# Filler rows that name different nodes, one joint product in the node stage, one-hots per tile, table rows stored one step later

## What was changed

Four things change. Filler rows now carry node numbers that differ from partition to partition. In the node stage ahead of the edge MLP, three float32 products per block (source weights, a one-row product for the bias, target weights) become one of 256 columns; the bias is laid down first for two blocks at a time, as a bfloat16 product with a three-row split of the bias, prepared at the start. The one-hots of the edge MLP are made by four operations of one tile each. In the two node stages that write a table, SP stores the table rows of step g in its step g + 3 and no longer in g + 2. The loads, waits and the loop helper are fitted to that.

```diff
@@ run_steps
-            for s in range(unroll):
-                step(s, s, 0)
-            with eng.Fori(1, steps // unroll) as i:
+            first = max(1, -(-lag // unroll))
+            for s in range(first * unroll):
+                step(s, s % unroll, s // unroll)
+            with eng.Fori(first, steps // unroll) as i:
@@ weight_loads
-            (b2c[:, :], t["L2_gnn_b"].rearrange("(o f) -> o f", o=1)),
+            (b2c[:, :], t["L2_gnn_b"].partition_broadcast(P)),
@@ node_sp
-                    if kind != 4:
-                        sp.wait_ge(n.pev, g + (n.done + 1))
...
-                        sp.dma_start(blocks_of(tab, g), row).then_inc(n.tab[kk], 16)
-            run_steps(sp, NSTEPS, 2, 2, step)
+                g, (kk, _) = s - 3, back(k, u, 3, 2)
+                if kind != 4 and live(g, NSTEPS):
+                    sp.wait_ge(n.pev, g + (n.done + 1))
...
+                    sp.dma_start(blocks_of(tab, g), row).then_inc(n.tab[kk], 16)
+            run_steps(sp, NSTEPS, 2, 3, step)
@@ gpsimd
             pool.memset(fill_a[:, :, D:D + 1], -1.0).then_inc(s_fillsrc, 1)
             pool.memset(fill_b[:, :, H3:H3 + 1], -1.0).then_inc(s_fillsrc, 1)
+            pool.iota(fill_i[:, :, D + 1], pattern=[[1, FILL_A]], base=0, channel_multiplier=FILL_A).then_inc(s_fillsrc, 1)
+            pool.iota(fill_b[:, :, H3 + 1], pattern=[[1, FILL_B]], base=0, channel_multiplier=0, allow_small_or_imprecise_dtypes=True).then_inc(s_fillsrc, 1)
+            pool.iota(fill_b[:, :, H3 + 2], pattern=[[0, FILL_B]], base=0, channel_multiplier=1, allow_small_or_imprecise_dtypes=True).then_inc(s_fillsrc, 1)
@@ node_pe
                             if kind == 2:
                                 at = j * 2 * D
-                                pe.matmul(res[:, at:at + D], lhsT=feat, rhs=wc[:, 0, :], start=True, stop=False)
-                                pe.matmul(res[:, at:at + D], lhsT=ones[0:1, :], rhs=b2c[:, :], start=False, stop=True)
-                                m = pe.matmul(res[:, at + D:at + 2 * D], lhsT=feat, rhs=wc[:, 1, :], start=True, stop=True)
+                                if j % 2 == 0:
+                                    w = min(2, BSTEP - j)
+                                    pe.matmul(res[:, at:at + w * 2 * D].rearrange("p (b f) -> p b f", f=2 * D)[:, :, 0:D], lhsT=ones_h[:, :],
+                                              rhs=bias2[:, :].unsqueeze(1).to_broadcast([P, w, D]), start=True, stop=False, skip_group_check=True)
+                                m = pe.matmul(res[:, at:at + 2 * D], lhsT=feat, rhs=wc_flat[:, 0:2 * D], start=False, stop=True, skip_group_check=True)
@@ vector, once at the start (the split of the bias into three bfloat16 rows)
+            c(dve.tensor_copy(part2[0], b2c[:, :]))
...
+            dve.scalar_tensor_tensor(out=bias2[:, :], in0=part2[2], scalar=bias_sel[:, 2:3], in1=part2[0], op0=ALU.mult, op1=ALU.add).then_inc(own.bias, 1)
@@ vector, mlp
-                    plain_onehot(p, kk, pst[:, kk, :, 0:1], onehot)
+                    for j in range(G):
+                        ins = dve.tensor_scalar(onehot[:, kk % 4, j], iota[:, :], pst[:, kk, j, 0:1], None, ALU.is_equal)
+                    ins.then_inc(p.oh, 1)
```

More of the change, by code:

```diff
@@ L314, in gnn_program @@
         wc = sb("wc", [P, 3, D])
-        b2c = sb("b2c", [1, D])
+        b2c = sb("b2c", [P, D])
+        bias2 = sb("bias2", [P, D], BF16)
+        wc_flat = wc[:, :, :].rearrange("p n f -> p (n f)")
         gamma2 = sb("gamma2", [P, D])
@@ L398, in gnn_program @@
         fill_a = take((FILL_A, EROW))
+        fill_i = fill_a.bitcast(I32)
         fill_b = take((FILL_B, ROW_B), BF16)
+        assert P * FILL_A <= N and FILL_B * P <= N
         row_of = take((NB, P), BF16)
@@ L617, in step @@
                         sp.dma_start(blocks_of(to, g), xnew[:, kk]).then_inc(n.st[kk], 16)
-                    if kind != 4:
-                        sp.wait_ge(n.pev, g + (n.done + 1))
[L620 to L623, removed]
-                        sp.dma_start(blocks_of(tab, g), row).then_inc(n.tab[kk], 16)
-            run_steps(sp, NSTEPS, 2, 2, step)
+                g, (kk, _) = s - 3, back(k, u, 3, 2)
+                if kind != 4 and live(g, NSTEPS):
+                    sp.wait_ge(n.pev, g + (n.done + 1))
+                    if kind == 2:
+                        tab, row = q_tab, tabrow[:, kk, 0:BSTEP * D].rearrange("p (b f) -> p b f", f=D)
+                    else:
+                        tab, row = h_tab, tabrow[:, kk].rearrange("p (b f) -> p b f", f=HROW)
+                    sp.dma_start(blocks_of(tab, g), row).then_inc(n.tab[kk], 16)
+            run_steps(sp, NSTEPS, 2, 3, step)
         @block.sync
@@ L637, in _ @@
                 sp.dma_start(dst_ap, src_ap).then_inc(s_win, 16)
-            sp.wait_ge(s_fillsrc, 4)
+            sp.wait_ge(s_fillsrc, 7)
             for c in range(COLS, TILES, FILL_A):
@@ L751, in _ @@
             pool.wait_ge(ranks.ranked, 1)
-            pool.wait_ge(s_fillsrc, 4)
+            pool.wait_ge(s_fillsrc, 7)
             pool.wait_ge(s_fill, FILLED)
@@ L1333, in _ @@
             gin_pe(1)
+            pe.wait_ge(own.bias, 3)
             node_pe(n2, 2)
@@ L1494, in _ @@
             prep.post(dve.tensor_reduce(small[:, 0:3], wc[:, :, :], mybir.AxisListType.X, ALU.add))
-            prep(dve.tensor_reduce(small[0:1, 3:4], b2c[:, :], mybir.AxisListType.X, ALU.add))
+            prep(dve.tensor_reduce(small[:, 3:4], b2c[:, :], mybir.AxisListType.X, ALU.add))
             prep(dve.tensor_scalar(small[:, 4:7], small[:, 0:3], 1.0 / D, None, ALU.mult))
-            prep(dve.tensor_scalar(small[0:1, 7:8], small[0:1, 3:4], 1.0 / D, None, ALU.mult))
+            prep(dve.tensor_scalar(small[:, 7:8], small[:, 3:4], 1.0 / D, None, ALU.mult))
             for n in range(3):
                 dve.tensor_scalar(wc[:, n, :], wc[:, n, :], small[:, 4 + n:5 + n], None, ALU.subtract)
-            prep(dve.tensor_scalar(b2c[:, :], b2c[:, :], small[0:1, 7:8], None, ALU.subtract))
+            prep(dve.tensor_scalar(b2c[:, :], b2c[:, :], small[:, 7:8], None, ALU.subtract))
             dve.wait_ge(s_prep_mm, 2)
@@ L1532, in _ @@
             dve.scalar_tensor_tensor(out=bias0[:, :], in0=bias_part[2], scalar=bias_sel[:, 2:3], in1=bias_part[0], op0=ALU.mult, op1=ALU.add).then_inc(own.bias, 1)
+            dve.wait_ge(own.bias, 2)
+            part2, rest2 = [b[:, 0:D] for b in bias_part], bias_rest[:, 0:D]
+            c(dve.tensor_copy(part2[0], b2c[:, :]))
+            c(dve.tensor_tensor(rest2, b2c[:, :], part2[0], ALU.subtract))
+            c(dve.tensor_copy(part2[1], rest2))
+            c(dve.tensor_tensor(rest2, rest2, part2[1], ALU.subtract))
+            c(dve.tensor_copy(part2[2], rest2))
+            c(dve.tensor_scalar(part2[0], part2[0], bias_sel[:, 0:1], None, ALU.mult))
+            c(dve.scalar_tensor_tensor(out=part2[0], in0=part2[1], scalar=bias_sel[:, 1:2], in1=part2[0], op0=ALU.mult, op1=ALU.add))
+            dve.scalar_tensor_tensor(out=bias2[:, :], in0=part2[2], scalar=bias_sel[:, 2:3], in1=part2[0], op0=ALU.mult, op1=ALU.add).then_inc(own.bias, 1)
             for s in range(NSTEPS):
```

## The computation

```python
x = _layernorm(x + L0(x, src, dst, edge_weight))  # weighted sum over edges, two dense branches
x = _layernorm(x + L1(x, src, dst))               # two GIN layers, 32 wide inside
x = _layernorm(x + L2(x, src, dst, edge_attr))    # edge MLP
x = _layernorm(x + L3(x, src, dst))               # attention over edges

def L2(x, row, col, edge_attr):
    msg_in = concat([x[row], x[col], edge_attr], axis=-1)
    h = msg_in @ W + b                            # W is 384 x 128
    msg = relu(normalize(h) * gamma + beta)
    return segment_sum(msg, row, num_segments=n)
```

## Baseline

| what | value |
|---|---|
| median of 3 runs | 14887.83 us (14885.27 to 14897.78) |
| the profiled execution, its span | 14900.13 us, 14898.2 us |
| POOL, DVE, PE busy, share of the span | 68%, 43%, 39% |
| chain that ended last: POOL, issue | 55%, 19% |
| gathers of the edge MLP (L796, q_tab): count, mean | 1760, 966 ns |
| idle time of POOL before them, of that issue | 923.1 us, 531.2 us |
| gathers of the GIN layer (L823, z_tab): mean; idle before them, of that issue | 945 ns; 539.3 us, 536.1 us |
| first gather stage, from 4583.94 us: wait of the chain for a gather of x | 22.91 us |
| one-hots of the edge MLP, one operation for four tiles (L1584) | 685 ns |
| a weighted one-hot of one tile in the first gather stage (L1573) | 367 ns mean |
| granted clock of PE, 9500 to 9900 us and 12300 to 12700 us | 0.51, 0.63 |

### One profiled run, no edit

How to read it: one execution, slowest core, us unless ns; L and a number is a source line. 1 busy time by engine, 2 the same in 40 slices (tenths; PEclk the granted TensorE clock), 3 DMA queues, 4 the chain that set the end, 5 groups by cost and what they waited for, 6 DMA issues and landing times.

```text
span 14898.2 us, 185002 instructions
## 1 busy us (share of the span) xinstructions
PE 5807.8 (39%) x42845; PEld 4768.0 (32%) x42846; DVE 6383.8 (43%) x23835; ACT 2071.4 (14%) x8809; POOL 10148.9 (68%) x10600
## 2 busy tenths in 40 slices
PE   7100002556645111111621111167888884444442
PEld 2000002333334000001521111147877774444442
DVE  9201113667765000001721111136777775666666
ACT  0000000000002111111100000015666662000000
POOL 4777777777773777776067777706777773777774
PEclk9655555768865555555555555559999996555555
DMA  4444448111214112111311111134555555333334
GB/s 109 126 126 139 126 141 73 52 50 52 52 51 63 47 46 46 46 46 46 108 23 20 20 20 20 19 51 118 131 129 129 129 128 96 80 80 80 80 80 80
DMA packets 1400759, 1138.69 MB, mean 76 GB/s; under 512 B 445658, under 2 KB 1261153, under 8 KB 1400001
## 3 DMA queue, kind: packets, MB, share of 16 engines
q0 software_dynamic: 335264, 554.74, 17.2%
q1 hardware_dynamic: 1049351, 567.53, 16.3%
q10 hardware_dynamic: 15778, 12.82, 0.3%
HBM read 871.70 MB, written 262.57 MB: 76 GB/s over the span
## 4 chain that ended last, share of the span: by engine, by line
POOL 55%; issue 19%; PE 4%; DVE 4%; DMA 2%; ACT 1%; DVEq 0%; SPq 0%; ACTq 0%; POOLq 0%
POOL work L796 33%; POOL rows_b L811 11%; POOL work L823 11%; DVE work L1843 2%; PE ps L1285 0%; PE ps L1284 0%; DMA work<-h_tab,pay_a 0%; PE ps L1283 0%; DMA work<-edges_a 0%; DVE work L1811 0%; PE ps L1240 0%; DMA work<-q_tab,pay_a 0%; DVE work L1757 0%; PE ps L1208 0%; PE ps L1324 0%
## 5 line engine op out<-in xcount | busy, mean ns | idle before, releaser
L796 POOL DMA_INDIRECT work<-q_tab,pay_a x1760 | 1700.4, 966 | 923.1 <-issue 531.2
L796 POOL DMA_INDIRECT work<-h_tab,pay_a x1760 | 1670.2, 949 | 735.6 <-issue 534.9
L796 POOL DMA_INDIRECT work<-in_x_dram,pay_a x1760 | 1716.1, 975 | 545.2 <-issue 535.8
L811 POOL DMA_INDIRECT rows_b<-work,big x1760 | 1686.5, 958 | 540.1 <-issue 536.1
L823 POOL DMA_INDIRECT work<-z_tab,work x1760 | 1662.9, 945 | 539.3 <-issue 536.1
L764 POOL DMA_INDIRECT edges_a<-work x1660 | 1626.8, 980 | 566.1 <-issue 507.5
L1581 DVE TENSOR_TENSOR big<-big,ps 128x128 f32 (+1 forms) x5280 | 1501.5, 284 | 961.6 <-PE ps L1106 562.3
L1824 DVE TENSOR_SCALAR work<-work,iota_p 128x512 bf16<-128x512 bf16 (+1 forms) x1320 | 563.2, 427 | 2370.1 <-PE ps L1219 1926.1
L1397 PE MATMUL ps<-work 128*128 128x129 f32 x3520 | 917.2, 442 | 1243.2 <-DVE work L1573 1241.2
L1106 PE MATMUL ps<-work 128*128 128x128 f32 x3520 | 751.1, 380 | 1406.4 <-DMA work<-in_x_dram,pay_a 1072.6
L1397 PEld LDWEIGHTS ps<-work 128*128 128x128 f32 x3520 | 788.2, 329 | 1279.8 <-DVE big L1581 1166.7
(11 more groups left out here) (334 smaller groups left out, 12431.8 us busy)
## 6 DMA issues: line engine op xcount, KB each, us to landing
work<-lo_rows SPq DMA_DIRECT2D x1320, 128.0 KB
work<-edges_a SPq DMA_DIRECT2D x440, 256.0 KB
work<-in_edge_attr_dram SPq DMA_DIRECT2D x166, 640.0 KB, 5.0
rows_b<-work SPq DMA_DIRECT2D x80, 550.0 KB, 7.3
work<-rows_b SPq DMA_DIRECT2D x110, 400.0 KB, 3.2
work<-in_x_dram,pay_a POOLq DMA_INDIRECT x1760
rows_b<-work,big POOLq DMA_INDIRECT x1760
work<-z_tab,work POOLq DMA_INDIRECT x1760
```

The source lines that it names most:

```text
L796: pool.indirect_dma_start(out=ring[:, at:at + width], out_offset=None, in_=table, in_offset=bass.IndirectOffsetOnAxis(ap=pay[:, e, 1:2], a ...
L811: pool.indirect_dma_start(out=rows_b, out_offset=bass.IndirectOffsetOnAxis(ap=pos_b[:, s * G + j:s * G + j + 1], axis=0), in_=message[:, k ...
```

## Timing with the edit

The edit saved 1.8% of the run time.

The changed kernel takes 14628.62 us (median of 4 runs, 14623.5 to 14647.13), the kernel before, with one run more, 14892.81 us. The ratio is 0.9823, with a 95% interval of 0.9806 to 0.984. The profiled execution after took 14647.13 us, with a span of 14645.1 us, 253.1 us less than the span of before.

What follows compares the result with a forecast made beforehand. Edge stages were taken as bound by POOL's gathers, node stages as chains with every piece on the path. Stage ends 95, joint product 81 and table store 20 us sum to 196 us: 14690 us predicted, between 14625 and 14770 us.

Steps and rivals of the forecast that it cites:

- Ends of the gather stages: Last tiles of four gather stages: different filler nodes give back 15, 22, 38 and 20 us, 95 us in all.
- Joint product: Node stage ahead of the edge MLP: products of 13.5 us a step get 5.8 us shorter in 14 steps, 81 us.
- Later table store: Node stage after the edge MLP: new rows' store no longer starts some 4 us late; 1.5 us a step, 20 us.
- One-hots: Edge MLP: DVE is busy for 1692 of 2400 us, so nothing was expected from the four one-tile operations.
- the way to a slower kernel: Edge MLP: four one-hots cost 1468 ns for 685, 783 ns x 440 groups reach the path; about 15035 us; slower 0.04.

## Looking back

### Why the prediction was right, and which of its steps were not

The prediction was 14690 us, between 14625 and 14770 us; 14628.62 us were measured, near the lower end. The main causes of the gain are two of about the same size: the one-row bias product that left the node stage ahead of the edge MLP (107 us), and the filler rows that no longer all read node 0 (102 us at the ends of four gather stages). Two smaller ones are the one-hots (26 us) and the later table store (25 us). The 196 us forecast were three terms; the measured difference is 264 us by the medians and 253 us by the profiled spans. So the sum was 57 us of span too small: 26 us in the joint product, 26 us in the one-hots, for which it had nothing, and the rest in small pieces. The measured time lies only 4 us inside the range, and that the range held is in part luck.

- **Ends of the gather stages, forecast 95 us: right.** The claim was that filler rows that all name node 0 back up the DMA queues at the end of each gather stage. Against 15, 22, 38 and 20 us forecast the four stages gave 22, 20, 38 and 22 us, 102 us in all. With the filler rows on node 0 again and nothing else undone, the four stages took 13 to 45 us more each, about 105 us in all. There the DMA engines moved 40 GB/s at 91% busy, where POOL's pace needs 53 GB/s. What the prediction left open is how many rows are needed. With all 128 filler rows of a tile on one node, but another node in the next tile, no end came back.
- **Joint product, forecast 81 us: right in its place, too small.** The term was a step's products falling from 13.5 to 7.7 us. They fell to 5.9 us on average, by 7.6 us in each of 14 steps, and the stage from 300 to 193 us, 107 us. At the lower clock the four bias products add only 0.2 us each, and 14 records of 256 columns take 6.0 us (four take 1.70 us), not 6.7: in the slowest step the products take 6.6 us. That alone would be 96 us (an estimate from that step). The step also took for granted that the clock stays. The granted clock of the stage was 0.50 before and 0.67 after; steps took 20.5 us at 0.50 before, and after 13.5 us at 0.63, 11.9 us at 0.77 and 9.9 us at 0.92. This is the largest part of the outcome, and with the three products put back alone the stage took 300 us again. Its main cause is the one-row bias product, about 1.0 us of the 1.87 us of a block: with the bias laid down ahead but the joint product parted in two, the stage took 187 us, so the joining itself gave nothing.
- **Weight loads.** The Trainium skill ("TensorE: Matmul & The Clock Gate", section "LDWEIGHTS (loading the stationary operand)") states that the time of a weight load goes by its columns and not by its rows. The trace of the kernel before agrees: the two loads of the one-row product took 0.50 us, and so did those of the 128-row product behind it.
- **Later table store, forecast 20 us: right.** The node stage behind the edge MLP went from 132 to 106 us. With the store put back alone it took 131 us.
- **One-hots, "I expect nothing": wrong.** The step that failed argued from DVE's busy share (1692 of 2400 us), which says that DVE has time and not whom its operations hold up. The one-hot operation for four tiles reads two operands from SBUF for 685 ns, and a gather that POOL starts meanwhile takes 1.3 us for 0.94. The edge MLP is bound by POOL, so this lies on the path: 26 us between the two kernels, and 60 us with the one operation put back alone. That each short one-hot would cost as much as a weighted one, the way to a slower kernel, did not hold: four short ones took 0.94 us, and DVE's 104 us more of busy time in that stage cost nothing.
- **The shared port.** The Trainium skill ("SBUF — State Buffer", section "SBUF: two separate sides") states that VectorE and GpSimd share a pair of ports as an exclusive lock, held by a VectorE operation with two SBUF inputs against a GpSimd operation that reads SBUF. The trace of the kernel before agrees: gathers that started in the 685 ns one-hot operation took 1.305 us, and the 197 that started in an operation of about the same length (659 ns), with one input from PSUM, took 0.944 us.
- **Not forecast, and nearly cancelling:** the sorting took 13 us less and the scatter by target 21 us more. In all six kernels, the changed one among them, that contain the three new POOL operations (they write the filler rows' node numbers) these stages took 2316 to 2320 and 2251 to 2256 us; in the two kernels without them 2330 to 2338 and 2230 to 2236 us. It does not go with the particular node numbers, as other numbers gave the same times. Whether the place of POOL's instructions does it, or that the filler rows no longer name node 0 (in the two kernels without the operations they do), the runs do not part.

The terms as measured add up to the spans: 102 + 107 + 26 + 25 + 13 - 21 is 252 us of 253 us.

### What to carry to other kernels

Padding rows should name different rows of the table they gather from: one row for all of them held up the ends of four stages here (102 us), where nothing hid it. A bias added by a one-row product between full products cost more than twice its own time here (1.0 us for 0.43); lay it down ahead, for several blocks at once, with full rows. Where POOL's gathers bound a stage, ask of each VectorE operation whether it reads two operands from SBUF and how long it runs, not how busy VectorE is.

### What was not expected of the hardware

- Gathers that all read one 512-byte row were served at 40 GB/s with the DMA engines 91% busy, and a load on another queue took up to 49 us beside them. Different rows in neighbouring gathers were enough for 51 GB/s, at 66% busy.
- A gather that starts during a 685 ns VectorE operation with two SBUF inputs took 1.3 us for 0.94; during a 659 ns one with an input from PSUM, 0.944 us. One that had started just ahead of the long operation was not held (0.946 us).
- Fewer products, a higher clock: the granted clock of the node stage ahead of the edge MLP rose from 0.50 (1.2 GHz) to a mean of 0.67, so that part of it ran at 2.4 GHz, although PE's busy time fell from 239 of 300 us to 124 of 193 us.
